# A feed-forward, attention, feed-forward kernel: a new VectorE order, block maxima scaled on GpSimd, a split down product, two transposed buffers and an unrolled loop in the first part

**Trace summary.** The page is one execution under the profiler, slowest core; times in us unless marked ns, Lnnn a source line. Parts: engine busy times, 40 slices in busy tenths (PEclk is TensorE's granted clock), DMA queues, the critical chain, the costliest instruction groups (busy, mean ns, idle before and its releaser), DMA issues.

```text
span 276.1 us, 5186 instructions
## 1 busy us (share of the span) xinstructions
PE 240.6 (87%) x1419; PEld 184.2 (67%) x1419; DVE 226.5 (82%) x609; ACT 179.1 (65%) x382; POOL 202.6 (73%) x274
## 2 busy tenths in 40 slices
PE   0592869999999999999999999979699899999995
PEld 0471537776877678978887776855368568667684
DVE  3877799999999967545879998768999898977883
ACT  2545467677867566665587877975658748747462
POOL 3666577978879997624667899536778898895682
PEclk9999599999999999999999999999799999999999
DMA  7700000000000000000000000000000110110103
GB/s 189 222 0 1 0 2 2 0 1 2 0 0 0 0 1 2 0 2 1 1 2 0 2 2 0 2 1 0 0 1 2 39 39 0 40 39 0 40 0 114
DMA packets 7422, 5.21 MB, mean 19 GB/s; under 512 B 294, under 2 KB 6630, under 8 KB 7398
## 3 DMA queue, kind: packets, MB, share of 16 engines
q1 hardware_dynamic: 6459, 4.38, 5.7%
q10 hardware_dynamic: 939, 0.56, 0.7%
HBM read 2.83 MB, written 2.10 MB: 18 GB/s over the span
## 4 chain that ended last, share of the span: by engine, by line
PE 39%; DVE 17%; POOL 17%; issue 16%; ACT 8%; DMA 1%; DVEq 0%; ACTq 0%; POOLq 0%
PE b_d L1262 8%; PE b_g L1213 5%; PE b_s L1303 4%; PE b_u L1223 3%; DVE hid L913 3%; POOL hq L502 3%; ACT xn L624 3%; POOL xq L476 2%; PE b_g L1237 2%; DVE h_ngrid L964 2%; PE b_x L1196 2%; PE b_d L1258 2%; DVE ffn_norm_stats L882 2%; PE b_g L1330 2%; PE b_u L1317 2%
## 5 line engine op out<-in xcount | busy, mean ns | idle before, releaser
L1213 PE MATMUL b_g<-wguT,xqT 128*128 128x352 f32 x128 | 46.2, 483 | 7.5 <-ACT hqT L692 4.3
L1262 PE MATMUL b_d<-wdT,hqT 128*128 128x128 f32 x372 | 50.5, 277 | 0.8 <-ACT hqT L692 0.7
L502 POOL TENSOR_TENSOR hq<-h_ngrid,h_nscale 128x352 f32<-128x352 f32 x63 | 48.2, 786 | 2.7 <-DVE h_ngrid L964 2.2
L483 POOL TENSOR_TENSOR h_v<-hid,h_inv 128x704 f32<-128x704 f32 x31 | 43.0, 1388 | 9.6 <-DVE h_inv L935 9.2
L1262 PEld LDWEIGHTS b_d<-wdT,hqT 128*128 128x128 f32 x372 | 45.8, 191 | 3.7 <-ACT hqT L692 0.8
L1223 PE MATMUL b_u<-wguT,xqT 128*128 128x352 f32 x128 | 45.2, 476 | 1.8 <-DVE hid L913 1.8
L692 ACT ACTIVATE hqT<-b_g 128x384 f32<-128x384 f32 x64 | 27.8, 487 | 13.1 <-PE b_g L1237 13.1
L1213 PEld LDWEIGHTS b_g<-wguT,xqT 128*128 128x128 f32 x128 | 22.4, 193 | 19.8 <-ACT hqT L692 7.2
L913 DVE TENSOR_TENSOR hid<-sg,b_u 128x704 f32<-128x704 f32 x32 | 27.8, 867 | 8.2 <-PE b_u L1223 6.8
L1223 PEld LDWEIGHTS b_u<-wguT,xqT 128*128 128x128 f32 x128 | 23.8, 196 | 15.5 <-DVE hid L913 4.3
L624 ACT ACTIVATE xn<-resid,ffn_norm_nmean_rstd,ffn_norm_rstd 128x128 f32<-128x128 f32 (+1 forms) x64 | 26.8, 483 | 8.1 <-POOL ffn_norm_nmean_rstd L449 8.1
(11 more groups left out here) (124 smaller groups left out, 472.5 us busy)
## 6 DMA issues: line engine op xcount, KB each, us to landing
out<-resid SPq DMA_DIRECT2D x7, 256.0 KB, 2.4
resid<-L_attn_x SPq DMA_DIRECT2D x2, 256.0 KB, 4.6
w_gate_raw<-L_ffn_w_gate ACTq DMA_DIRECT2D x1, 176.0 KB
w_up_raw<-L_ffn_w_up SPq DMA_DIRECT2D x1, 176.0 KB
w_down_raw<-L_ffn_w_down ACTq DMA_DIRECT2D x1, 176.0 KB, 5.1
out<-resid SPq DMA_DIRECT2D x1, 128.0 KB, 1.9
out<-resid SPq DMA_DIRECT2D x2, 64.0 KB, 1.6
qkv_raw<-L_attn_W_q ACTq DMA_DIRECT2D x1, 64.0 KB, 4.3
```

Source lines behind the costliest of these rows:

```text
L483: g.tensor_tensor(h_v4[:, j, :].rearrange("p (n k) -> p n k", k=BLOCK), hid[:, j, :, :].rearrange("p t (n k) -> p (t n) k", k=BLOCK), h_in ...
L502: g.tensor_tensor(hq[:, j, t, 0:F].rearrange("p (n k) -> p n k", k=BLOCK), h_ngrid[:, j, t * F:(t + 1) * F].rearrange("p (n k) -> p n k", ...
L1213: last = t_.matmul(b_g[:, t, 0:F], xqT[:, par, c * P:(c + 1) * P], wguT[:, 0, :], start=True, stop=True)
L1262: last = t_.matmul(at, hqT[0:r, t, c * P:(c + 1) * P], wdT[0:r, c, :], start=not start and not before_last and c == 0, stop=(c == FC - 1))
```

**Old kernel.**

| | before |
|---|---|
| time, median of 3 runs | 278.87 us |
| profiled execution: its own time | 277.87 us |
| profiled execution: span | 276.1 us |
| TensorE busy | 240.6 us (87%) |
| VectorE busy | 226.5 us (82%) |
| GpSimd busy | 202.6 us (73%) |
| ScalarE busy | 179.1 us (65%) |
| mean granted TensorE clock | 0.98 |

**Computes.**

```python
def fp4_quant_dequant(x):                      # blocks of 16 along the last dim
    scale = jnp.maximum(jnp.max(jnp.abs(xb), axis=-1, keepdims=True) / 6.0, 1e-12)
    xn = xb / scale
    q = _GRID[jnp.searchsorted(_MID, jnp.abs(xn))] * jnp.sign(xn) * scale
def fp4_linear(x, w):
    return jnp.einsum('bsk,nk->bsn', fp4_quant_dequant(x), fp4_quant_dequant(w))
def ffn(x, w_gate, w_up, w_down):              # 128 -> 352 -> 128
    h = jax.nn.silu(fp4_linear(x, w_gate)) * fp4_linear(x, w_up)
    return fp4_linear(h, w_down)
x = x + 0.5 * ffn(layernorm(x), w_gate, w_up, w_down)
x = x + causal_attention(layernorm(x), W_q, W_k, W_v)
x = x + 0.5 * ffn(layernorm(x), w_gate, w_up, w_down)
```

**Change tried.** In the first part alone:

- `steps` writes steps 2 to 5 out instead of looping over them.
- The scaled block maxima of the hidden values (`h_down`) are computed on GpSimd under a semaphore of their own, `s_hdown`, at two new places of its order.
- VectorE has a step function of its own, `first_ffn_step`. The moments of the next rows are followed by `h_take_magic`, and the aggregate by `x_add_square`; before, `x_add_square` came right behind the moments. `h_inverse` stands behind `h_add_magic`, and `h_add_magic` of the second pair ahead of `h_largest`.
- `hqT` has two buffers, and the copy into it waits for the down product of two pairs earlier.
- Of the down product of a first pair, tile 1 is moved into the next step, between the transposes of the second pair and the second gate product.

```diff
-        hqT = sb("hqT", [P, 2, FC * P])
+        hqT = sb("hqT", [P, 2, 2, FC * P])
...
-            loop(eng, first, 2, B - 3, 2)
+            steps(first, 2, B - 3)
...
+            def h_down(n, j, start):          # GpSimd
+                pool.wait_ge(s_hmath, n + 1)
+                if not start:
+                    pool.wait_ge(s_hns, n - 1)
+                g.tensor_scalar(h_down_scale[:, j, :].rearrange("p (a c) -> p a c", c=4), h_amax[:, j, :, 0:4],
+                                TIE_DOWN / 6.0, LEAST_SCALE, ALU.mult, ALU.max).then_inc(s_hdown, 1)
...
+                        if start and pair(2 * k - 1):      # part 0, behind h_rescale, ahead of x_quotient
+                            h_down(2 * g - 1, 1, k == 1)
...
+                        if start and seq(k):               # part 2, ahead of x_rescale
+                            h_down(2 * g, 0, k == 0)
...
             def h_copy(n, start):             # ScalarE
                 for t in range(2):
                     act.wait_ge(s_hT, 2 * n + t + 1)
-                    if not start:
-                        act.wait_ge(s_down, 2 * n - 1 + t)
-                    s.activation(hqT[:, t, :], b_g[:, t, 0:FC * P], ACT.Copy).then_inc(s_hqT, 1)
+                    if n >= 2:
+                        act.wait_ge(s_down, 2 * n - 3 + t)
+                    s.activation(hqT[:, n % 2, t, :], b_g[:, t, 0:FC * P], ACT.Copy).then_inc(s_hqT, 1)
...
+            def first_ffn_step(b, k, new_rows=True, parts=(0, 1, 2, 3)):     # VectorE
+                g = b
+                x1, x2 = rows_to_scale(0, b, k, new_rows), rows_to_normalise(0, b, k, new_rows)
+                if 0 in parts:
+                    if pair(2 * k - 1):
+                        hidden(2 * g - 1, 1)
+                    if x1:
+                        x_largest(x1[0], x1[1])
+                        x_down(x1[0])
+                    if pair(2 * k - 1):
+                        h_largest(2 * g - 1, 1)
+                    if x1:
+                        x_inverse(x1[0])
+                    if pair(2 * k - 2):
+                        h_add_magic(2 * g - 2, 0)
+                    if pair(2 * k - 1):
+                        h_inverse(2 * g - 1, 1, k == 1)
+                if 1 in parts:
+                    if x2:
+                        moments(ffn_norm, x2[0], x2[0], False)
+                    if pair(2 * k - 2):
+                        h_take_magic(2 * g - 2, 0, k == 1)
+                    if x2:
+                        dve.wait_ge(ffn_norm.s_stats, x2[0] + 1)
+                        mean_variance(ffn_norm)
+                    if x1:
+                        x_add_square(x1[0])
+                    if seq(k):
+                        hidden(2 * g, 0)
+                if 2 in parts:
+                    if pair(2 * k - 1):
+                        h_add_magic(2 * g - 1, 1)
+                    if seq(k):
+                        h_largest(2 * g, 0)
+                    if x1:
+                        x_take_square(x1[0])
+                    if pair(2 * k - 1):
+                        h_take_magic(2 * g - 1, 1, k == 1)
+                    if seq(k):
+                        h_inverse(2 * g, 0, k == 0)
...
                         if pair(2 * k - 3):                # TensorE
                             h_transpose(2 * g - 3, 1, False, seq(k), not start and k == B + 1)
+                        if start and pair(2 * k - 4):
+                            down(2 * g - 4, 0, g - 2, b - 2, k - 2, start, (1,))
                         if seq(k):
                             gate(2 * g + 1, 1, g, k % 2, "silu" if k < 2 else "copied")
...
                         if pair(2 * k - 2):
-                            down(2 * g - 2, 0, g - 1, b - 1, k - 1, start)
+                            down(2 * g - 2, 0, g - 1, b - 1, k - 1, start, (0,) if start else (0, 1))
```

More of the change, by code:

```diff
@@ L168, in macaron_kernel @@
         s_hmath = sem("h_scale_math")
+        s_hdown = sem("h_down_scale_by_gpsimd")
         s_hinv = sem("h_inv_ready")
@@ L223, in __init__, with h_largest_done, wait_h_down @@
                 self.s_rows = sem(f"{name}_rows_ready")
+        def h_largest_done(n):
+            return n + 1 if n < PAIRS * B else 2 * n + 1 - PAIRS * B
+        def wait_h_down(eng, n):
+            if n < PAIRS * B:
+                eng.wait_ge(s_hdown, n + 1)
+            else:
+                eng.wait_ge(s_hmath, 2 * n + 2 - PAIRS * B)
         ffn_norm = LayerNorm("ffn_norm")
@@ L636, in h_scales @@
             def h_scales(n, j, start):
-                act.wait_ge(s_hmath, 2 * n + 2)
+                wait_h_down(act, n)
                 if not start:
@@ L921, in h_down @@
             def h_down(n, j, start):
-                dve.wait_ge(s_hmath, 2 * n + 1)
+                dve.wait_ge(s_hmath, h_largest_done(n))
                 if not start:
@@ L931, in h_inverse @@
             def h_inverse(n, j, start):
-                dve.wait_ge(s_hmath, 2 * n + 2)
+                wait_h_down(dve, n)
                 if not start:
@@ L1011, in step @@
                         if pair(2 * k - 1):
-                            h_down(2 * g - 1, 1, start and k == 1)
+                            if not start:
+                                h_down(2 * g - 1, 1, False)
                             h_inverse(2 * g - 1, 1, start and k == 1)
@@ L1036, in step @@
                             h_add_magic(2 * g - 1, 1)
-                        if seq(k):
-                            h_down(2 * g, 0, start and k == 0)
+                        if seq(k) and not start:
+                            h_down(2 * g, 0, False)
                         if not start and k == B - 1:
@@ L1145, in rows @@
                 return part
-            run_layers(dve, ffn(0), rows(0), att_step, ffn(B), rows(B), weights)
+            run_layers(dve, first_ffn_step, rows(0), att_step, ffn(B), rows(B), weights)
         @block.tensor
@@ L1238, in h_transpose, with down @@
                     last.then_inc(s_hT, 1)
-            def down(n, j, g, b, k, start):
+            def down(n, j, g, b, k, start, some=range(2)):
                 before_last = not start and k == B - 2
-                for t in range(2):
+                for t in some:
                     if j == 0 and t == 0 and isinstance(g, int) and g == 0:
@@ L1261, in down @@
                         r = P if c < FC - 1 else FLAST
-                        last = t_.matmul(at, hqT[0:r, t, c * P:(c + 1) * P], wdT[0:r, c, :],
+                        last = t_.matmul(at, hqT[0:r, j, t, c * P:(c + 1) * P], wdT[0:r, c, :],
                                          start=not start and not before_last and c == 0,
```

**Effect.** Change in run time: -1.5%.

The changed kernel takes 274.44 us (median of five runs, 274.00 to 274.64) against 278.61 us for the kernel before in the same session. The ratio is 0.9847, with a 95% interval of 0.9829 to 0.9864: 4.2 us less. The forecast was 3.1 us less, from 278.87 to 275.8 us, with a range down to 273.8.

The account below looks back on a forecast made before the run. VectorE was taken to set the 11.22 us loop step, TensorE close behind. Four loop steps give 2.4 us, step 1 perhaps 0.3, the rest little: about 3.1 us less in sum, 275.8 us, range 273.8 to 278.0.

Parts of the forecast that it names:

- VectorE sets the loop with its 0.46 us wait: Loop steps of 11.22 us: VectorE bounds them, idle only 0.46 us ahead of x_sum for its own moments; the new order removes this.
- Both engines' floors meet near 10.5 us, so a step takes 10.6: Loop: VectorE and TensorE both come down to about 10.5 us of work; a step takes 0.6 us less, four give 2.4.
- Step 1 gives perhaps 0.3 us: Step 1, ahead of the former loop: it was to get shorter by perhaps 0.3 us.
- Two scaled maxima leave VectorE and save time; on GpSimd they cost 0.2 us each, out of idle time: Loop step: VectorE saves 0.17 us and somewhat less; GpSimd takes about 0.2 us each from 1.66 us of idle time.
- Steps 6 to 9 gain little, partly paid back: Steps between attention pieces, TensorE and GpSimd nearly full: a covered wait of some 0.3 us in two steps, partly paid back.
- the strongest way to a slower time: h_inverse waits for GpSimd's h_down behind a long rescale, 0.4 us late twice a step: 280.5 us; chance of slower 0.09.
- The unrolled steps bring little: Steps 2 to 5 written out instead of looped: little gain, as both steps of an iteration had the same length.

**Why the prediction came close, and which of its steps were wrong.**

The measured outcome, 274.4 us against 278.6, is mostly due to one thing: a VectorE instruction that waited for a long chain over four engines stood in front of work that was ready. `x_sum` needs the square of the quantised rows in b_x, made by ScalarE. The kernel before, ScalarE and VectorE:

```profile
66.46 0.76 ACT L668 ACTIVATE sg<-b_g 128x704 f32<-128x704 f32 x1 [0.41 <-PE b_g L1213]
66.48 0.86 DVE L882 BATCH_NORM_STATS2 ffn_norm_stats<-resid 128x6 f32 x4
67.12 0.60 ACT L651 ACTIVATE b_x<-x_v 128x512 f32<-128x512 f32 x1
```

The moments ended at 67.34 us, the square at 67.72, and x_sum started at 67.80. The row notes 0.46 us of idle time there in each loop step, and `h_take_magic`, whose data was ready, stood behind it. The change puts `h_take_magic` and the aggregate (0.8 and 0.3 us) into that gap. With the new order and the written-out loop alone the kernel took 273.94 us against 277.62, where the written-out loop alone gave only 0.6 us; the whole change is not told apart from that (ratios 0.9864 and 0.9847, intervals overlapping). With x_sum put back ahead of `h_take_magic` in the changed kernel, and nothing else, it took 281.66 us, 3.0% more than the whole change and more than the kernel before; that price is not the order's alone, as the maxima on GpSimd then make the square later still. The Trainium skill, "PSUM — Partial Sum Buffer", section "Engine vs sequencer instructions", says that the queues of ScalarE, VectorE and GpSimd are strictly first in, first out; these traces agree, as in step 1, where VectorE idled for 1.37 us with a ready `h_take_magic` next in line.

Point by point:

**VectorE sets the loop with its 0.46 us wait.** Right about the engine, wrong about the releaser, and the wait was worth more than its row: from the moments to the next instruction VectorE took 1.32 us before and 0.72 us with the order alone, 0.60 us less. The prediction said that x_sum waits for its own moments, because the row names them. With VectorE's order untouched and only the down product split, the wait vanished, and the kernel took 274.27 us against 277.92. The split starts the gate product earlier, so silu and the square end earlier. That is also why the parts don't add up: in the loop, order and split each shorten the same wait. (The split alone gained another 1.3 us between the end of the loop and attention, for which no cause was shown.) A loop step takes 11.22 us with neither, 10.58 with the order, 10.79 with the split, and 10.40 with both and the maxima left on VectorE.

**Both engines' floors meet near 10.5 us, so a step takes 10.6.** The size came out 0.12 us too long, 10.48 us, and four steps gave 3.06 us and not 2.4. The working behind it did not hold. TensorE was given 10.54 us of work a step, as 11.22 less two noted waits of 0.33 and 0.35 us; steps of 10.48 and, with the maxima on VectorE, 10.40 us lie below that. The noted waits again understate the lost time: before the change the transposes of the rows started 1.17 us after those of hq (61.63, 62.80), and 0.66 us after them in the changed kernel, where they did not wait (69.72, 70.38). VectorE's saving was put together from 0.46 us of wait and some 0.3 us of maxima; the order alone gave 0.64 us a step, and the maxima nothing. That the sum fits so well is in part luck.

**Step 1 gives perhaps 0.3 us.** This is the term that was mis-sized most: it gave 1.6 us. VectorE in step 1, before and after:

```profile
34.15 0.69 DVE L945 SCALAR_TENSOR_TENSOR x_sum<-b_x,x_v 128x512 f32<-128x512 f32 x1 [1.37 <-issue]
34.75 0.88 DVE L964 SCALAR_TENSOR_TENSOR h_ngrid<-b_s,h_sum 128x704 f32<-128x704 f32 x1
```

```profile
32.62 0.87 DVE L985 SCALAR_TENSOR_TENSOR h_ngrid<-b_s,h_sum 128x704 f32<-128x704 f32 x1
...
33.71 0.69 DVE L966 SCALAR_TENSOR_TENSOR x_sum<-b_x,x_v 128x512 f32<-128x512 f32 x1
```

Here the gate product ran at a granted clock of 0.50, the lower level, after TensorE had been idle, so silu and the square were late and x_sum waited 1.37 us instead of 0.46. The order alone took the interval between the products `hid` of pairs 1 and 2 from 7.87 to 6.73 us, 1.1 us less. The remaining 0.45 us of the changed kernel goes with the clock: its gate product took 2.27 us against 2.71, before and with the order alone. In 32 to 34 us the clock was granted 1.00, against 0.71 before and 0.58 with the order alone. That this is due to a part of the change wasn't shown.

**Two scaled maxima leave VectorE and save time; on GpSimd they cost 0.2 us each, out of idle time.** Wrong, and the step that cost most: with the maxima left on VectorE the kernel is 1.8 us faster. They were priced after a GpSimd operation on 4 columns. On 44 columns one takes 0.36 us, and it fills the 0.53 us from the end of hq (91.67) to the start of xq (92.20). From start to start hq and xq are 2.06 us apart with it (90.14, 92.20) and 1.48 us without (89.95, 91.43), so it costs GpSimd 0.58 us. On VectorE the same operation takes 0.14 to 0.19 us, and in the loop, behind the new order, the next instruction starts no more than 0.10 us after it. The Trainium skill, "GPSIMD Engine Reference", section "8. Key points", calls the DVE (VectorE) structurally about twice as fast for elementwise work; the durations here agree, at 1.9 to 2.6 times. In the loop the move brought nothing: a step takes 10.48 us with it and 10.40 without. What VectorE saved became a wait for the up product, with `hid` starting 0.55 us after the start of h_inverse instead of 0.33. TensorE has a pause ahead of the transposes in both kernels. From the start of the up product to theirs it is 1.48 us with the maxima on GpSimd and 1.41 us with them on VectorE, against 1.18 us where TensorE doesn't pause; that 0.07 us is the difference of the steps but for 0.01. The pause is for silu, which the transposes follow by 0.05 us, and silu stands on ScalarE behind `h_nscale`, which waits for the maxima. TensorE and ScalarE after the change:

```profile
61.23 1.41 PE L1276 MATMUL b_g<-wguT,xqT 128*128 128x352 f32 x4
62.91 0.24 ACT L662 ACTIVATE h_nscale<-h_down_scale 128x44 f32<-128x44 f32 x1 [1.12 <-POOL h_down_scale L495]
63.17 0.74 ACT L689 ACTIVATE sg<-b_g 128x704 f32<-128x704 f32 x1
```

Silu starts 1.94 us after the gate product here, and 1.87 us with the maxima on VectorE (61.47, 63.34).

**Steps 6 to 9 gain little, partly paid back.** Wrong in sign: the lead shrank by 1.1 us up to attention, and by 0.7 us up to the last down product. GpSimd works without a pause up to 96 us there, on attention's rows too, and the maxima lengthen it. GpSimd, VectorE and TensorE after the change, in steps 6 and 7:

```profile
90.14 1.53 POOL L519 TENSOR_TENSOR hq<-h_ngrid,h_nscale 128x352 f32<-128x352 f32 x2
91.76 0.36 POOL L495 TENSOR_SCALAR h_down_scale<-h_amax 128x44 f32<-128x44 f32 x1
92.16 0.43 DVE L956 RECIPROCAL h_inv<-h_down_scale 128x44 f32<-128x44 f32 x1 [1.55 <-POOL h_down_scale L495]
92.20 1.06 POOL L486 TENSOR_TENSOR xq<-x_ngrid,x_nscale 128x512 f32<-128x512 f32 x1
...
93.31 0.66 PE L1259 MATMUL b_x<-ident,xq 128*128 128x128 f32 x4 [1.04 <-POOL xq L486]
...
104.46 0.43 DVE L956 RECIPROCAL h_inv<-h_down_scale 128x44 f32<-128x44 f32 x1 [1.51 <-POOL h_down_scale L495]
```

This is the mechanism that the prediction gave as the strongest way to a slower time, h_inverse late behind a rescale. In the loop VectorE did not wait for them, but here it did, for 1.55 and 1.51 us. With the maxima back on VectorE, TensorE's wait for xq was 0.47 us, and the whole kernel took 271.75 us against 277.62 before, 1.8 us better than the change by the ratios.

**The unrolled steps bring little.** Right: the loop written out alone gave 0.6 us, none of it in the length of a loop step.

The sum in the profile is 1.59 us for step 1, 3.06 us for the loop steps, 0.07 us behind at the start and 0.74 us lost after the loop, that is 3.84 us at the last down product. The forecast time owes something to luck: its 0.3, 2.4 and 0.4 us landed within 1.4 us of the measured time because errors of opposite sign, in step 1 and the loop on one side and in steps 6 to 9 on the other, partly cancelled.

**What to carry to other kernels.**

When an instruction waits on several semaphores, compare the end of every one of its inputs with its start before naming what it waits for; the input that ends just ahead of it (0.08 and 0.09 us here) is the likely releaser, and the way to shorten the wait may lie three engines away. Put work whose data is ready between the start of a long chain and the instruction that consumes it, above all where the chain is longest; here that was step 1, with a wait of 1.37 us against 0.46 in the loop. Weigh a wait by the starts of the instructions around it in a trace with it and one without, as its noted length can be less than what it costs. Before moving a small operation to another engine, look for the stretch in which that engine never pauses, and price it by an operation of its own width.

**What the runs showed of the hardware.**

- A wait may be booked to the wrong engine: in the loop the rows ahead of x_sum named VectorE's moments in the three profiles that had the wait (the kernel before, the loop written out, and x_sum put back ahead of `h_take_magic`), while the square on ScalarE ended 0.08 and 0.09 us before its start and the moments 0.46 and 0.68 us.
- A tensor_scalar operation on 128x44 elements took 0.36 us on GpSimd and put the start of the next instruction off by 0.58 us; on VectorE it took 0.14 to 0.19 us. There the next instruction, the reciprocal that reads its result, started 0.17 us after it (65.22 to 65.39, before the change); with an instruction next that doesn't read it, that was 0.06 us (62.55 to 62.61, new order with the maxima on VectorE).
- A noted wait can be less than what it costs: the 0.46 us ahead of x_sum went with 0.60 us between the starts of the moments and of the next instruction (1.32 us with the wait, 0.72 without).
- TensorE's granted clock fell to 0.50, its level of 1.2 GHz, in the idle time that begins at about 23 us, and came back between about 31 and 34 us, in each kernel at another moment: in the stretch 32 to 34 us it was 0.71 before, 1.00 after and 0.58 with the order alone. A gate product of four matmuls took 2.71 us in it, and 1.35 us at full clock.
